# A token mix before three products, computed on GpSimd, moved into the products as a second accumulated matmul

### What is the reference?

```
def q_shift_1d(x, shift=1, gamma=0.25):      # 32 channels from the token before, 32 from the one behind,
    ...                                      # the other 64 unchanged
    return jnp.concatenate([fwd, bwd, x[:, :, c2:]], axis=-1)

xx = q_shift_1d(x)
k = (x * mix_k + xx * (1 - mix_k)) @ Wk.T
v = (x * mix_v + xx * (1 - mix_v)) @ Wv.T
r = (x * mix_r + xx * (1 - mix_r)) @ Wr.T
y = (sigmoid(r) * wkv_scan(spatial_decay / T, spatial_first / T, k, v)) @ Wo.T
x = layernorm(x + y)
...   # then two attentions of 16 heads of 64, feed-forward, experts, and layer 1
```

### What does the change do?

The products of a pair no longer read mixed tokens. Each is made as two accumulated matmuls, the plain tokens with weights scaled by `mix` and the shifted tokens with weights scaled by `1 - mix`, from the tile `rk_scaled` of the first stage, which is no longer overwritten. The seven GpSimd operations of each pair go, with the tile `rp_diff` and the semaphore `mixed`; TensorE waits for ScalarE's shift instead.

```diff
         rp_xT = r.take(TWO, T)
         rp_xx = r.take(TWO, T)
-        rp_diff = r.take(TWO, T)
-        rp_mix = [rk_scaled[:, k, :, :] for k in range(3)]
...
             def pair_product(o, at_, k):
-                return nc.tensor.matmul(o[:, at_:at_ + TWO * T], w_rwkv[:, k, :], flat(rp_mix[k]), start=True, stop=True)
+                nc.tensor.matmul(o[:, at_:at_ + TWO * T], rk_scaled[:, k, 0, :], flat(rp_xT), start=True, stop=False)
+                return nc.tensor.matmul(o[:, at_:at_ + TWO * T], rk_scaled[:, k, 1, :], flat(rp_xx), start=False, stop=True)
 
             def pair_kr(i, o):
-                pe.wait_ge(rp.mixed, 2 * i + 1)
+                pe.wait_ge(rk.shift_sb, AHEAD + i + 1)
                 pair_product(o, 0, 0)
                 pair_product(o, TWO * T, 2).then_inc(rp.kr, 1)
 
             def pair_v(i, o):
-                pe.wait_ge(rp.mixed, 2 * i + 2)
                 pair_product(o, 0, 1).then_inc(rp.v, 1)
...
-            def mix(k):
-                nc.gpsimd.tensor_scalar(flat(rp_mix[k]), flat(rp_diff), cols[("mix_k", "mix_v", "mix_r")[k]][:, 0:1], None,
-                                        ALU.mult)
-                pool.drain()
-                return nc.gpsimd.tensor_tensor(flat(rp_mix[k]), flat(rp_mix[k]), flat(rp_xx), ALU.add)
-
...
-                i = pair_at(u, 0)
-                if i is not None:
-                    pool.wait_ge(rk.shift_sb, AHEAD + i + 1)
-                    need(pool, rp.v, i)
-                    nc.gpsimd.tensor_tensor(flat(rp_diff), flat(rp_xT), flat(rp_xx), ALU.subtract)
-                    pool.drain()
-                    mix(0)
-                    mix(2).then_inc(rp.mixed, 1)
...
-                i = pair_at(u, 0)
-                if i is not None:
-                    mix(1).then_inc(rp.mixed, 1)
```

More of the change, by code:

```diff
@@ L140, in build @@
         class rp:
-            mixed = sem("rp_mixed")
             kr = sem("rp_kr")
```

### Where does the old version spend its time?

The page is one execution under the profiler, slowest core; times in us unless marked ns, Lnnn a source line. Parts: engine busy times, 40 slices in busy tenths (PEclk is TensorE's granted clock), DMA queues, the critical chain, the costliest instruction groups (busy, mean ns, idle before and its releaser), DMA issues.

```text
span 2067.3 us, 47928 instructions
## 1 busy us (share of the span) xinstructions
PE 1879.9 (91%) x16935; PEld 1490.1 (72%) x16935; DVE 1430.0 (69%) x3597; ACT 1191.4 (58%) x3980; POOL 565.3 (27%) x894
## 2 busy tenths in 40 slices
PE   3899999999999999999599999788887887699998
PEld 1788888888888888887377777566665554567776
DVE  5578788888887887776465766478786798354443
ACT  1577676676767767766244544277775666133333
POOL 1132222322223221111221221144544576021110
PEclk8899999999999999999799999899999999599999
DMA  7100000000000000000200000100000000000000
GB/s 223 28 2 2 2 2 2 2 2 2 2 2 2 2 2 2 2 2 2 71 1 1 1 1 1 36 2 2 2 2 12 22 12 2 0 0 11 11 4 17
DMA packets 30226, 25.68 MB, mean 12 GB/s; under 512 B 5276, under 2 KB 26788, under 8 KB 29992
## 3 DMA queue, kind: packets, MB, share of 16 engines
q1 hardware_dynamic: 29992, 22.62, 3.8%
HBM read 20.52 MB, written 2.10 MB: 11 GB/s over the span
## 4 chain that ended last, share of the span: by engine, by line
issue 62%; POOL 16%; POOLq 10%; PE 10%; DVE 1%; DMA 0%; DVEq 0%; ACT 0%
POOL X L1817 3%; POOL work L931 3%; PE bank L1938 2%; PE bank L1925 2%; PE bank L1927 2%; POOL work L1608 2%; POOLq L934 2%; POOLq L911 1%; POOL H L935 1%; POOL work L1033 1%; POOL X L1618 1%; PE bank L1905 1%; POOL work L912 1%; POOLq L1607 1%; POOLq L1816 1%
## 5 line engine op out<-in xcount | busy, mean ns | idle before, releaser
L682 ACT ACTIVATE work<-bank,work 128x128 f32<-128x128 f32 x1024 | 363.1, 402 | 208.2 <-DVE work L761 208.2
L523 PE MATMUL bank<-work,wbig 128*128 128x128 f32 x2048 | 262.4, 277 | 0.5 <-ACT work L745 0.5
L523 PEld LDWEIGHTS bank<-work,wbig 128*128 128x128 f32 x2048 | 246.1, 193 | 1.2 <-ACT work L745 0.8
L682 ACT ACTIVATION_READ_ACCUMULATOR work<-bank,work 128x1 f32 x1024 | 246.5, 241 | 0.0
L768 DVE TENSOR_TENSOR work<-work 128x512 f32<-128x512 f32 x256 | 179.1, 700 | 19.8 <-issue 0.9
L761 DVE TENSOR_REDUCE work<-bank 128x4 f32<-128x512 f32 x256 | 159.0, 684 | 33.6 <-PE bank L562 33.6
L697 ACT ACTIVATE work<-bank 128x512 f32<-128x512 f32 x256 | 168.8, 660 | 23.2 <-PE bank L536 23.2
L536 PE MATMUL bank<-ident,work 128*128 128x128 f32 x1024 | 158.1, 277 | 11.8 <-DVE work L768 11.8
L536 PEld LDWEIGHTS bank<-ident,work 128*128 128x128 f32 x1024 | 114.5, 141 | 58.7 <-issue 31.3
L2098 DVE TENSOR_TENSOR work<-wff,bank 128x320 f32<-128x320 f32 (+1 forms) x128 | 62.5, 489 | 127.7 <-ACT wff L2013 127.2
L1167 ACT ACTIVATE work<-bank,col_b 128x512 f32<-128x512 f32 x128 | 87.2, 687 | 106.5 <-PE bank L1095 106.3
(11 more groups left out here) (314 smaller groups left out, 4045.7 us busy)
## 6 DMA issues: line engine op xcount, KB each, us to landing
wbig<-in_moe_w SPq DMA_DIRECT2D x2, 1536.0 KB, 9.2
work<-in_mask_l SPq DMA_DIRECT2D x8, 256.0 KB, 2.9
out<-X SPq DMA_DIRECT2D x8, 256.0 KB, 2.3
H<-in_moe_w SPq DMA_DIRECT2D x3, 512.0 KB, 5.6
wff<-in_moe_w SPq DMA_DIRECT2D x1, 1024.0 KB
X<-in_x SPq DMA_DIRECT2D x1, 512.0 KB, 4.2
wbig<-in_sa_wq SPq DMA_DIRECT2D x1, 512.0 KB, 3.8
wbig<-in_sa_wk SPq DMA_DIRECT2D x1, 512.0 KB, 4.6
```

The source lines that it names most:

```text
L523: last = nc.tensor.matmul(o[:, j * T:(j + 1) * T], w[:, t * 128:(t + 1) * 128], src, start=True, stop=True)
L682: last = nc.scalar.activation(at_probs[:, g, h, :], bank[g][:, h * T:(h + 1) * T], ACT.Exp, bias=at_nmax[:, g, h:h + 1], accum_out=at_den[ ...
```

### How long did it take before?

| | |
|---|---|
| time, median of 3 runs | 2069.05 us (2067.74 to 2070.21) |
| the profiled execution: its own time | 2069.05 us |
| its span in the trace | 2067.3 us |
| mean granted clock of TensorE | 0.961 |
| busy, share of the span: TensorE matmul (PE) | 1879.9 us, 91% |
| TensorE weight load (PEld) | 1490.1 us, 72% |
| VectorE (DVE) | 1430.0 us, 69% |
| ScalarE (ACT) | 1191.4 us, 58% |
| GpSimd (POOL) | 565.3 us, 27% |

### What was predicted before the run?

The prediction took TensorE to bound the first attention stage: 2069 us before, plus 15.1 us for 36 added products, 0 us for the removed GpSimd work, less 1 us for waits, gives 2083 us, range 2077 to 2088.

### What happened to the run time?

The kernel now needs 0.68% more time.

The change made the kernel slower: 2084.02 us (median of 6 runs, 2080.9 to 2087.55) against 2070.22 us before (6 runs), a ratio of 1.0068 with a 95% interval of 1.0057 to 1.0079. The medians differ by 13.8 us; the ratio makes it 14.1 us, and its interval 11.8 to 16.4 us. The profiled execution has a span of 2080.2 us, 12.9 us over the one before.

The account below looks back on a forecast made before the run.

Parts of the forecast that it names:

- What bounds the stage: In the first attention stage TensorE sets the pace, busy 881.79 of 900 us at a granted clock of 0.99.
- The removed work: Removing GpSimd's seven operations in each of the 12 pairs counts 0 us, as nothing shows TensorE waiting for them.
- The price of a product: Each added 256-column product of the pairs costs TensorE 0.42 us, so 36 of them add 15.1 us.
- The discount of 1 us for waits: About 1 us off for TensorE's waits in the pairs' steps, such as 7.6 us in all behind VectorE's scaling.
- The rival of idle time: The first attention stage's 18.2 us of idle TensorE time would hold all 15.1 us, leaving 2069 us; no change, chance 0.06.

### Why was the prediction right, and the two terms that were off?

The main cause: the change puts 36 more f32 products of 256 columns on TensorE, in a stage that TensorE bounds. With those products alone added, and GpSimd's mixing kept, the kernel took 2084.53 us, as the full change did (2084.02 us). With the mixing removed alone it took 2068.37 us, against 2068.95 us for the kernel before measured beside both.

- **What bounds the stage.** The prediction held that TensorE sets the pace, from its 881.79 us busy in 900, at a granted clock of 0.99. Right: with 0, 36 and 72 products added, the stretch from the stage's first projection to the last product of a pair took 751.2, 766.8 and 782.6 us. Each 36 were paid in full.
- **The removed work.** It held that freeing GpSimd brings nothing, since the weight loads of the products waited only 3.7 us, nearly all of it issue. Right within what the runs can tell: the removal alone has a ratio of 0.9996 (0.9986 to 1.0005). GpSimd passed the freed time in waiting for VectorE's statistics, 367.9 us instead of 300.6 between 100 and 700 us.
- **The price of a product.** It took 0.42 us from the difference between two products (0.95 us) and one (0.53 us). In the changed kernel products start 0.43 to 0.44 us apart and the whole is 15.6 us for 36, or 0.433 us each, so the sum of 15.1 us was 0.5 us short. Rows are rounded to 0.01 us, and each 0.01 us in the difference becomes 0.4 us when it is multiplied by 36.
- **The discount of 1 us for waits.** This step was wrong. It assumed that the new products would fill some of TensorE's waits, such as those behind VectorE's scaling. TensorE's idle time in the stretch was 9.46 us before and 9.49 us after, and 9.51 us with 72 products: none was filled. The likely reason is that those waits hang on scores that TensorE makes in the same step, so that whatever is put between the steps delays wait and work alike. The waits before name the links, between 100 and 700 us: VectorE's maximum waited for the scores (21.5 us), ScalarE's exponential for the maximum (130.6 us), TensorE's transposes for the scaling (6.9 us). No run put the products inside such a wait. The prediction had this reason in hand and should have set the term to 0.
- **The rival of idle time.** It supposed that 18.2 us of idle TensorE time in the stage would hold the added work. The unchanged idle time above refutes it. It was also miscounted: of the 18.2 us between 100 and 1000 us no more than 9.46 lay in the stretch with the pairs, less than the 15.1 us that they were to hold, and 4.7 us lay in the last step, behind all of them.
- **Why 2083 us was so close.** In part by luck. The two errors, 0.5 us too little and 1 us too much taken off, make 15.6 instead of 14.1 us. The measured difference is 14.1 us by the ratio, with an interval of 11.8 to 16.4, which holds both. The two profiled executions differ by 12.9 us: 15.6 us in the stretch, less a start 0.6 us earlier and 2.4 us at the stage's end, and 0.3 us more behind it. That the part at the stage's end belongs to the change isn't shown. From the last product of a pair to the next stage's first transpose it was 175.8 us before and 173.4 with the change; 175.4 with products added and mixing kept, and 174.1 in each of three runs: mixing alone removed, 72 products, and the added products in bf16. The two longest are the two that keep the mixing, and with one trace of each this can't be told from chance; but in the kernel before, the mixing's last multiplication started at 727.7 us and the stage's last step began only at 967.0 us. The length goes roughly with the clock granted from that last step to the next stage: 0.74 before and 0.69 with products added and mixing kept, 0.82 in the three runs of 174.1 us, 0.90 with the change.

The price also follows from two pages of the Trainium skill. "TensorE: Matmul & The Clock Gate", section "Wait — 56ns, not 53.3ns?", puts the spacing of matmuls of N columns at full clock at N / 2.4 GHz plus some 2.5 ns, which is 109 ns for 256 columns, an estimate by that page. "FP8 and Floating Point Precision", section "TensorE Precision Notes", says that true FP32 takes four passes, so by both pages an estimate of 437 ns. The trace agrees with both: 0.43 to 0.44 us between f32 products, and 0.11 us from a bf16 product of 256 columns to what follows it.

### What carries over to other kernels?

Where TensorE is busy 98% of a stage at full clock, as here, expect work that is moved to it from a less busy engine to be paid in full: price it by the start-to-start time of a like instruction, and take nothing off for idle time unless that idle time would pass without the new work, too. Free an engine only if a row shows the bounding engine waiting for it; 65 us off GpSimd were worth nothing here. And if a product has to be added, its type is the lever where the rounding can be borne: the same 36 products cost 3.9 us in bf16 and about 15 us in f32.

### What did the runs show of the hardware?

- An addition on GpSimd holds up a multiplication on VectorE. In the stretch of the pairs VectorE's 208 scalings of 128x512 took 149.43 us with the mixing kept and products added, and 144.35 us in the changed kernel, which has the same matmuls and no mixing; the first row below is of the former, the second of the latter. In the kernel before they took 145.81 us.

```profile
59.90:826.50 766.60, 149.43 (x208) 1.00 0.01 2
```

```profile
60.10:826.90 766.80, 144.35 (x208) 1.00 0.01 2
```

The difference lies in 10 scalings before and in 11 with the products added, and each of these starts while GpSimd's addition for r runs; no scaling of the changed kernel is slow. One such place in the kernel before, and the same with the products added:

```profile
200.07 0.64 POOL L912 TENSOR_TENSOR work<-work 128x256 f32<-128x256 f32 x1
200.44 0.81 DVE L768 TENSOR_TENSOR work<-work 128x512 f32<-128x512 f32 x1
```

```profile
201.81 0.73 POOL L913 TENSOR_TENSOR work<-work 128x256 f32<-128x256 f32 x1
201.89 1.20 DVE L769 TENSOR_TENSOR work<-work 128x512 f32<-128x512 f32 x1
```

Both scalings end 0.54 or 0.55 us after the addition does, where an undisturbed one takes 0.69 us in all. The one of before meets the addition near its end and loses 0.1 us, the other near its start and loses 0.5 us; so it is the timing of the two that makes 1.5 us before and 5 us there. Once, at 437.34 us of the latter, the scaling came first: it took 0.69 us, and the addition 1.09 instead of 0.73. "SBUF — State Buffer" in the Trainium skill, section "SBUF: two separate sides", tells of a port pair that VectorE and GpSimd share under an exclusive lock; the trace agrees: in these places whichever came first held up the other. The 5 us did not reach the end, since VectorE is not what bounds the stage.

- A fall of the clock at the thin end of a stage moved a profile by 2.4 us without any change of the work there. The output product took 3.66 us in the profile before and 2.02 us in the one after, with the granted clock over that end of the stage at 0.70 and 0.89, mixes of the 1.2 and 2.4 GHz levels. From start to start the last transposes, the product ahead of the output product and the output product took 0.46, 0.31 and 1.64 us less after, which is the whole 2.4 us. Ahead of it TensorE had run at full clock and then stood idle 0.45 to 1.25 us before each group of transposes. A difference between two single traces of a few microseconds should be located before it is explained.
